# Retention in a fused audio tower: keys with tokens on partitions by transposing the kept keys, and the decay of scores as one operation over four PSUM banks

### What does this kernel compute?

```python
gammas = 1.0 - 2.0 ** (-5.0 - jnp.arange(H, dtype=jnp.float32))
q = (x @ wq.T + bq).reshape(B, T, H, D)
k = (x @ wk.T + bk).reshape(B, T, H, D)
v = (x @ wv.T + bv).reshape(B, T, H, D)
idx = jnp.arange(T)
rel = idx[None, :] - idx[:, None]
decay = jnp.where(rel[None] >= 0, gammas[:, None, None] ** rel[None].astype(jnp.float32), 0.0)
scores = jnp.einsum('bihd,bjhd->bhij', q, k) / math.sqrt(D)
scores = scores * decay[None]
out = jnp.einsum('bhij,bjhd->bihd', scores, v).reshape(B, T, E)
gate = jax.nn.silu(x @ wg.T + bg)
return gate * out
```

### What does the change do?

The keys by tokens come from transposing the kept keys `kt`, which hold the bias already, where they came from a second projection of the tokens. So the addition of the bias on VectorE is gone, with its tile and its row of constants, and the multiplication by `decay_j` reads PSUM. The decay of scores is one operation on 126 x 1008 elements where it was two on 126 x 504.

```diff
-            def project_k_tokens(q, w, i):
+            def turn_k(q, w, i):
+                pe.wait_ge(k_copied, q + 1)
                 pe.wait_ge(silu_done, q + 1)
                 for b in range(2):
-                    m = pe.matmul(p_b[0:HALF, b * F:(b + 1) * F], xt[:, tokens(b, 1)], wk[:, :], start=True, stop=True)
-                m.then_inc(k_tok_done, 1)
+                    m = pe.transpose(p_b[0:HALF, b * F:(b + 1) * F], kt[:, w % 2, tokens(b, 1)], ident[:, :])
+                m.then_inc(k_turned, 1)
...
             def decay_k(q, w, i):
-                dve.wait_ge(k_tok_done, q + 1)
-                Chain(dve, k_step, q, 1).link(
-                    dve.tensor_tensor(k_sum[:, :, :], p_b[0:HALF, 0:2 * F].rearrange("t (b f) -> t b f", b=2),
-                                      bk_row[:, :].unsqueeze(1).to_broadcast([HALF, 2, F]), ALU.add))
                 since(dve, state_done, q)
-                dve.tensor_tensor(k_decay[:, :, :], k_sum[:, :, :], decay_j[:, :].unsqueeze(1).to_broadcast([HALF, 2, F]),
-                                  ALU.mult).then_inc(k_decayed, 1)
+                dve.wait_ge(k_turned, q + 1)
+                dve.tensor_tensor(k_decay[:, :, :], p_b[0:HALF, 0:2 * F].rearrange("t (b f) -> t b f", b=2),
+                                  decay_j[:, :].unsqueeze(1).to_broadcast([HALF, 2, F]), ALU.mult).then_inc(k_decayed, 1)
...
-                    for g in range(2):
-                        heads = slice(g * 4, g * 4 + 4)
-                        m = dve.tensor_tensor(probs[:, n % 2, heads, :].rearrange("t (r p) x -> t r (p x)", p=2),
-                                              p_s[0:HALF, 2 * g:2 * g + 2, 0:2 * HALF],
-                                              decay[:, heads, :].rearrange("t (r p) x -> t r (p x)", p=2), ALU.mult)
-                    m.then_inc(decayed, 1)
+                    dve.tensor_tensor(probs[:, n % 2, :, :].rearrange("t (r p) x -> t r (p x)", p=2), p_s[0:HALF, :, 0:2 * HALF],
+                                      decay[:, :, :].rearrange("t (r p) x -> t r (p x)", p=2), ALU.mult).then_inc(decayed, 1)
```

More of the change, by code:

```diff
@@ L855, in mixture0 @@
         lmr_h = k.sb(ctx, "lmr_h", [HALF, NC])
-        wq, wk, wv, wg, before_f, decay_i, decay_j, same, decay, bv, bg1, prio, bk_row, wg1 = kept
+        wq, wk, wv, wg, before_f, decay_i, decay_j, same, decay, bv, bg1, prio, wg1 = kept
         p_x = [k.ps(ctx, f"p_xf{r}") for r in range(2)]
@@ L925, in _ @@
             sp.dma_start(decay[:, :, :], d["decay"]).then_inc(consts, 16)
-            for name, to, n in (("bv", bv, QT * F), ("prio", prio, E), ("bk", bk_row, F), ("region", base, E)):
+            for name, to, n in (("bv", bv, QT * F), ("prio", prio, E), ("region", base, E)):
                 sp.dma_start(to[:, :], bass.AP(d[name].tensor, 0, [[0, HALF], [1, n]])).then_inc(consts, 16)
@@ L929, in _ @@
                 sp.dma_start(to[:, :], d[name]).then_inc(consts, 16)
-            sp.wait_ge(consts, 240)
+            sp.wait_ge(consts, 224)
         @block.tensor
@@ L1146, in retain_and_route @@
         q_decay = k.sb(ctx, "q_decay", [F, 2, 2, HALF])
-        k_sum = k.sb(ctx, "k_sum", [HALF, 2, F])
         k_decay = k.sb(ctx, "k_decay", [HALF, 2, F])
@@ L1185, in retain_and_route @@
         v_added = k.sem("v_added")
-        k_tok_done = k.sem("k_tok_done")
-        k_step = k.sem("k_step")
+        k_turned = k.sem("k_turned")
         k_decayed = k.sem("k_decayed")
@@ L1356, in _ @@
                                (2, scores(2)), (2, values(1)), (4, route_logits), (1, project_g), (1, project_v),
-                               (2, scores(3)), (5, route_places), (2, values(2)), (4, turn_logits), (1, project_k_tokens)), HEAD)
+                               (2, scores(3)), (5, route_places), (2, values(2)), (4, turn_logits), (1, turn_k)), HEAD)
         @block.scalar
@@ L1907, in audio_tower @@
                 k.sb(top, "same", [F, F]), k.sb(top, "decay", [HALF, HEADS, HALF]), k.sb(top, "bv", [HALF, QT * F]),
-                k.sb(top, "bg1", [128, 1]), k.sb(top, "prio", [HALF, E]), k.sb(top, "bk_row", [HALF, F]), k.sb(top, "wg1", [F, 32]))
+                k.sb(top, "bg1", [128, 1]), k.sb(top, "prio", [HALF, E]), k.sb(top, "wg1", [F, 32]))
         base = k.sb(top, "base", [HALF, E])
@@ L1969 @@
                               a["L1_attn_bk"], np.zeros(F, np.float32), np.zeros(F, np.float32), a["L1_attn_bg"]], axis=1)
-    rows["bk"] = a["L1_attn_bk"][None, :]
     rows["wq"] = a["L1_attn_wq"].T
```

### What does the profiler show before the change?

How to read it: one execution, slowest core, us unless ns; L and a number is a source line. 1 busy time by engine, 2 the same in 40 slices (tenths; PEclk the granted TensorE clock), 3 DMA queues, 4 the chain that set the end, 5 groups by cost and what they waited for, 6 DMA issues and landing times. The chain is left out here.

```text
span 1868.4 us, 43373 instructions
## 1 busy us (share of the span) xinstructions
PE 1579.8 (85%) x13426; PEld 1257.8 (67%) x13427; DVE 963.8 (52%) x2980; ACT 768.9 (41%) x1490; POOL 723.6 (39%) x1082
## 2 busy tenths in 40 slices
PE   8669998998466499999999799898989860899999
PEld 5459987987365267777777465555555540799998
DVE  4780232033388625545555577877777762233333
ACT  7666202600265143333331366565656540344443
POOL 0452200500253577666664224545444463111111
PEclk9669999999665599999999899999999985899999
DMA  6321598099686221111110001111111114233333
GB/s 174 102 95 37 143 242 234 5 242 248 201 247 202 81 57 52 48 44 46 46 46 7 5 20 35 35 35 33 36 30 39 28 44 152 90 102 101 101 104 94
DMA packets 178240, 172.04 MB, mean 92 GB/s; under 512 B 34373, under 2 KB 164277, under 8 KB 176594
## 3 DMA queue, kind: packets, MB, share of 16 engines
q1 hardware_dynamic: 162562, 137.02, 26.0%
q0 software_dynamic: 15552, 33.33, 5.8%
HBM read 117.34 MB, written 52.93 MB: 91 GB/s over the span
## 5 line engine op out<-in xcount | busy, mean ns | idle before, releaser
L895 POOL DMA_INDIRECT xs_f<-xn_dram,rows x240 | 228.9, 954 | 113.5 <-issue 67.3
L1838 ACT ACTIVATE hid_i<-p_ui,b1e 128x256 f32<-128x256 f32 x280 | 117.6, 471 | 205.9 <-PE p_ui L1791 204.3
L1521 DVE TENSOR_TENSOR probs_g<-p_sc,decay 126x504 f32<-126x504 f32 x256 | 161.7, 673 | 61.5 <-PE p_sc L1288 60.2
L476 PE MATMUL p_c<-x_buf,toep 126*126 126x128 f32 x768 | 159.4, 290 | 24.1 <-DMA toep<-filt_dram 20.4
L529 DVE TENSOR_TENSOR x_buf<-p_c,x_buf 126x512 f32<-126x512 f32 x64 | 44.3, 692 | 213.8 <-PE p_c L477 213.8
L477 PE MATMUL p_c<-x_buf,toep 126*126 126x128 f32 x768 | 148.8, 276 | 0.0
L1472 POOL DMA_INDIRECT xs_dram<-xs,idx x128 | 129.2, 1009 | 49.2 <-issue 47.1
L492 ACT ACTIVATE x_buf<-p_p 126x512 f32<-126x512 f32 x128 | 79.1, 618 | 151.5 <-PE p_p L455 151.5
L476 PEld LDWEIGHTS p_c<-x_buf,toep 126*126 126x126 f32 x768 | 116.3, 191 | 36.1 <-issue 17.6
L1020 ACT ACTIVATE hid<-p,b 128x512 f32<-128x512 f32 x128 | 88.0, 687 | 127.0 <-PE p L951 126.0
L1802 PE MATMUL p_yi<-w,hid_i 128*128 x1120 | 138.5, 277 | 0.7 <-issue 0.3
(11 more groups left out here) (234 smaller groups left out, 3134.7 us busy)
## 6 DMA issues: line engine op xcount, KB each, us to landing
toep<-filt_dram SPq DMA_DIRECT2D x192, 248.1 KB
xs_i<-xs_dram SPq DMA_DIRECT2D x70, 128.0 KB, 2.0
h_i<-h_dram SPq DMA_DIRECT2D x70, 128.0 KB, 2.0
out<-res SPq DMA_DIRECT2D x70, 128.0 KB, 1.7
h_dram<-ht SPq DMA_DIRECT2D x32, 252.0 KB
att_dram<-x_buf POOLq DMA_DIRECT2D x4, 2016.0 KB, 11.0
h<-h_dram SPq DMA_DIRECT2D x16, 504.0 KB
att<-att_dram SPq DMA_DIRECT2D x64, 126.0 KB
```

What stands on the lines that cost most here:

```text
L476: pe.matmul(to, near, x[:, o, :, p, ch * B:(ch + 1) * B], start=True, stop=False)
L895: pool.indirect_dma_start(xs[:, c % 2, b, :], None, xn_dram[:, :], bass.IndirectOffsetOnAxis(ap=rows[:, p, b * EP + c:b * EP + c + 1], axi ...
L1521: m = dve.tensor_tensor(probs[:, n % 2, heads, :].rearrange("t (r p) x -> t r (p x)", p=2), p_s[0:HALF, 2 * g:2 * g + 2, 0:2 * HALF], deca ...
L1838: m = act.activation(hid[:, u, c, :], p_u[u][c // 2][:, c % 2 * RB:(c % 2 + 1) * RB], ACT.Relu, bias=b1e[:, u, c:c + 1])
```

### How long did it take before?

| what | us |
|---|---|
| median of 3 runs | 1871.25 (1870.03 to 1876.29) |
| profiled execution, its own time | 1870.11 |
| profiled execution, its span | 1868.4 |
| busy in the span: PE, DVE, ACT, POOL | 1579.8, 963.8, 768.9, 723.6 |
| busy in 1300 to 1400 us: PE, DVE, ACT, POOL | 85.74, 76.97, 54.89, 47.42 |

### What did the forecast say?

The prediction took TensorE to set the pace in the retention stage. It summed 24.5 us of waiting and 22 us of slow clock to 46.5 us saved, so 1825 us, with a range of 1812 to 1846 us.

### Faster or slower?

Change in run time: -3.1%.

The changed kernel takes 1811.8 us (median of 4 runs, 1810.26 to 1819.35), beside 1870.64 us before: a ratio of 0.9694 (95% interval 0.9654 to 0.9733), about 57 us by the ratio; the two medians lie 58.8 us apart.

What follows compares the result with a forecast made beforehand.

Steps and rivals of the forecast that it cites:

- The collision: Retention stage: the keys' multiplication by decay, held by GpSimd's rows, made TensorE wait 13 times, 24.5 us in all.
- The clock term: Behind each TensorE stall the granted clock halves, losing 1.7 us; if the stall lowers it, 13 give back 22 us.
- PSUM as the way out: The keys' multiplication, reading PSUM, takes about 0.42 us and is done before TensorE gets to the state.
- the dropped addition: VectorE's addition that reads PSUM takes 0.42 us beside GpSimd's sends; no saving was counted for removing it.
- strongest case for a slower kernel: GpSimd also holds PSUM reads, stalls stay, one decay operation takes longer: about 1879 us; slower by over 0.3%: chance 0.02.
- The transposes: On TensorE, they have the shape of the matmuls they replace and were counted as equal.
- The single decay operation: One operation for two saves VectorE a little, mostly where TensorE isn't waiting; counted as nothing.

### Why was the prediction right in its main cause and 13 us short?

**Main cause.** The kernel got faster because VectorE's multiplication of the keys by their decay no longer collides with GpSimd's multiplication of its rows. Both of its operands lay in SBUF, as did GpSimd's; where the two met, in 12 of 32 groups, it took 2.6 to 2.9 us for 0.43. With GpSimd's rows moved ahead of its sends (the indirect DMAs that it issues) and nothing else changed, the old kernel took 1822.05 us for 1871.38, a ratio of 0.9749: about 47 us of the 57, with every instruction kept.

**The collision was priced rightly.** The prediction added 24.5 us of waiting for the keys and 22 us of slow clock behind the stalls, 46.5 us; the moved rows gave 47. It counted one stall too many: twelve multiplications were long, the thirteenth wait was one of 0.16 us, and at 1.7 us each twelve stalls make 20 us of slow clock. It read the cause from three things in the timeline: the same instruction took 0.43 us in most groups, the long ones lay beside one GpSimd operation, and they ended 0.3 us behind it. That GpSimd is what holds VectorE is shown by the moved rows, since the multiplication then took 0.42 to 0.43 us in all 32 groups.

**The clock term was right, with a condition that the trace couldn't settle.** The prediction counted 1.7 us behind each stall, if it is the stall that lowers the clock. Six matmuls whose result is thrown away, put into each stall of the old kernel, left the collision as it was; the kernel took 1849.96 us, about 19.5 us less by the ratio, with the granted clock at 0.99 for 0.94 between 1160 and 1410 us. TensorE gained by doing more. The Trainium skill, "TensorE: Matmul & The Clock Gate", Part 1, says of this clock that its default is throttled and that activity releases it; the two traces agree.

**PSUM as the way out: shown for the operations beside it, not for the multiplication.** The prediction took it that an operation with one operand from PSUM isn't held, and leaned on the dropped addition, which took 0.42 us beside GpSimd's sends; but the sends don't hold the multiplication with both operands in SBUF either. What shows it are VectorE's other operations with one operand from PSUM. With the addition dropped and the keys read from PSUM in the old kernel, 36 decay operations, 13 gates and 13 states lay beside GpSimd's rows and took 0.67, 0.67 and 0.41 us at the median, within 0.01 us of what they take elsewhere. The prediction's strongest case for a slower kernel, that GpSimd holds such reads as well, falls with them. The Trainium skill, "SBUF — State Buffer", section "Who interferes with whom", says that a VectorE instruction with two SBUF inputs contends with a GpSimd instruction that reads SBUF, and that one with at most one, outside the modes that use two ports, doesn't; the 12 long multiplications and these 62 operations agree. The cast that was held in the changed kernel has one SBUF input, and the trace doesn't show in which mode it ran.

The multiplication itself no longer met the rows in any group once it read PSUM. Without the addition ahead of it, it started some 0.4 us earlier against the rows. With GpSimd's order kept that is 0.64 us ahead of them or more (in one group of the changed kernel it started as they ended), where it had been held when it started 0.23 to 0.61 us ahead. In the old kernel's last group it started 0.80 us ahead of the rows, still with both operands in SBUF, and was not held (1515.22 us against 1516.02 us, 0.42 us long). So the change may have ended the collision by reading PSUM, by starting earlier, or by both; no run here reads SBUF at the earlier start.

**The step that failed: the dropped addition was given no time.** The prediction said that TensorE sets the pace and that VectorE has idle time in every group, and counted only the wait and the clock. That is true of a whole group, but not of its stretch from the routing index to the queries: there VectorE runs index, addition, multiplication, decay of scores, gate and state back to back, and TensorE waits for it, 0.75 + 0.38 + 0.31 us in one such stretch without a collision. So the addition's 0.42 us lay on the path in many groups. With the rows moved, taking it out as well, and the bias with it, brought the kernel from 1822.05 to 1813.74 us, and TensorE's waits for the decay of scores and for the state from 7.8 and 6.5 us to 4.0 and 2.2 us. The sign was in the trace of before: TensorE waited 7.5 us in the stage for the decay of scores and 5.6 us for the state, and both stand behind the addition in VectorE's list.

**The two other parts are small.** The transposes were counted as equal to the matmuls. They are half as many instructions, and are still worth nothing here: alone in the old kernel they took 1871.25 us (ratio 0.9998, 0.9983 to 1.0013), since TensorE then waited 15.1 us for the decay of scores where it had waited 7.5. The single decay operation, counted as nothing, is worth about 3 us by an estimate from the traces (0.21 us in each of 16 pairs of groups) and can't be told apart by the times: 1814.4 us without it, 1811.8 us with it.

By the ratios, then, 47 us belong to the collision and 10 us to the addition, which are the 57 us of the whole change; by the medians it is 49 and 8 of 59. The forecast of 1825 us fell short by the addition. The lower end of its range lay 0.2 us above the result, because it allowed little for a second chain. One collision is left in the changed kernel's trace: there GpSimd's rows held VectorE's cast of the routing index for 2.65 us in one group, which cost about 5 us.

### What carries over to other kernels?

Look at the longest of an instruction beside its median: an operation of fixed shape that is six times as long in some groups, as here, may have met something, and its neighbours in time on the other engines say what. Another place in the other engine's list is then worth more than a shorter list: here the order alone gave 47 us, the addition off VectorE's list 8 to 10 us, and the transposes nothing. A stall of TensorE can cost more than its length: here 1.9 to 2.2 us, and some 1.7 us in the clock behind it, so a stall that can't be removed may be filled with work. Before an engine's work is counted as free, read its chain in the stretch that ends the other's waits, not its busy share.

### What did the runs show of the hardware that was not expected?

- The multiplication that was held had started first by the records: 0.23 to 0.61 us ahead of GpSimd's rows, in one case 1207.67 us against 1208.26 us with a length of 0.42 us when alone. It then ended 0.29 us behind both of GpSimd's operations, which take 2.04 us together. The Trainium skill, "SBUF — State Buffer", section "SBUF: two separate sides", says that of a VectorE operation with two SBUF inputs and a GpSimd operation, whichever starts first gets the shared ports for its whole instruction. The recorded starts don't agree with that; whether GpSimd had taken them before its recorded start was not tried. The held cast of the changed kernel started 0.58 us ahead of the rows in the same way.
- GpSimd's sends, the indirect DMAs, do not hold the same multiplication. With the rows moved it lay wholly beside one in 10 groups and took 0.42 to 0.43 us, as here:

```profile
1241.37 0.98 POOL L1472 DMA_INDIRECT xs_dram<-xs,idx  x1 [0.30 <-issue]
...
1241.88 0.43 DVE L1506 TENSOR_TENSOR k_decay<-k_sum,decay_j 126x256 f32<-126x256 f32 x1
```

- One operation over four PSUM banks takes 1.20 us for 1008 elements a partition; two of 504, which overlap in part, take 1.26 us together.
